# Unnormalised q in the chunk products, Gram products ahead of v, weights in the rows and a gate in five parts

## What was changed

The list of the second layer is reordered: k and beta, then q, then the Gram products, then v and the FIR filters. The Gram and chunk products take q as it is; its norms are computed beside them, and `ro`, now on VectorE, multiplies the output by them. Inverse square roots are taken by a power on GpSimd, in place of Sqrt on ScalarE and a reciprocal. Scatters 0 to 15 go out before the Gram products, 16 to 31 wait for them to end. The mixing weights are computed before the scatters and travel in column 129 of each token row; ScalarE's `y1` scales by them, and `back1` is four wide additions in place of 32 narrow ones. The gate has five parts, the last two of one chunk each.

```diff
+GATES = ((0, 2), (2, 4), (4, 6), (6, 7), (7, 8))
...
-HEAD = ([('pj', 1, 0), ('ds', 1)] + [('scatter1', n) for n in range(0, 32)] + [('pj', 1, 1), ('pj', 1, 2), ('pj', 1, 3), ('lh', 1), ('l2', 1),
-        ('pj', 0, 1), ('pj', 2, 1), ('stack', 1, 2), ('beta',), ('pj', 0, 0), ('pj', 0, 2), ('pj', 0, 3), ('kb',), ('lh', 0), ('l2', 0), ('pj', 2,
-        0), ('pj', 2, 2), ('pj', 2, 3)] + [('stack', 0, n) for n in range(0, 4)] + [('stack', 1, 0), ('stack', 1, 1), ('stack', 1, 3), ('qq',),
-        ('mix',), ('vh',)] + [('gr', n) for n in range(0, 8)] + [('din',)] + [('sub', n) for n in range(2, 16)] + [('dout',)])
+HEAD = ([('pj', 1, 0), ('ds', 1)] + [('scatter1', n) for n in range(0, 8)] + [('pj', 1, 1), ('pj', 1, 2), ('pj', 1, 3),
+        ('lh', 1), ('beta',), ('l2', 1)] + [('scatter1', n) for n in range(8, 16)] + [ ('pj', 0, 0), ('pj', 0, 1), ('pj', 0, 2), ('pj', 0, 3), ('kb',), ('qq', 0)]
+        + [('gr', n) for n in range(0, 8)] + [('scatter1', n) for n in range(16, 32)] + [('din',)] + [('pj', 2, n) for n in range(4)]
+        + [('stack', c, n) for c in range(2) for n in range(4)] + [('qq', 1)] + [('sub', n) for n in range(2, 10)] + [('vh',)]
+        + [('sub', n) for n in range(10, 16)] + [('dout',)])
...
-PLAN = {'fir': (('gr', 7), ('dout',)),
+PLAN = {'fir': (('pj', 2, 3), ('dout',)),
...
- 'gates': (23, 42, 48),
- 'width': (19, 15, 14),
+ 'gates': (23, 42, 48, 55),
+ 'width': (19, 15, 14, 8),
...
-    backs = [("back1", i) for i in range(2 * NT)]
+    backs = [("back1", u, k) for u in range(2) for k in range(2)]
...
     (VectorE)
-                    w.wait_ge(rnorm_ready, x + 1)
-                    own.after(e.reciprocal(rn, rn))
+                    w.wait_ge(rnorm_ready, 1)
...
-                elif k == "qq":
-                    w.wait_ge(norm_ready, 2)
-                    to_heads(qnT, Qh).then_inc(kq_ready, 1)
+                elif k == "qq" and s[1]:
+                    w.wait_ge(q_square, 2)
+                    own.after(to_heads(FL, FS))
+                    settle()
+                    own.after(e.tensor_reduce(qss, v3(FL), AX, ALU.add))
+                    settle()
+                    e.tensor_scalar(qss, qss, 1e-6, None, ALU.add).then_inc(q_norm, 1)
...
+                elif k == "ro":
+                    _, n, u = s
+                    w.wait_ge(q_norm, 2)
+                    w.wait_ge(psum.full(s))
+                    w.wait_ge(psum.full(("bi", 7)))
+                    e.tensor_tensor(c4(DEL)[:, 4 * u:4 * u + 4, n, :], b4(bank(s)[:, 0:128]),
+                                    bc_last(qrn.rearrange("p (b n) -> p b n", n=8)[:, 4 * u:4 * u + 4, n], 32), ALU.mult).then_inc(s_empty(s), 1)
...
-                elif k == "y1":
-                    sorted_out(s, NTL[0] + s[1], 256)
                 elif k == "back1":
-                    n, kk = (list(range(0, NT, 2)) + list(range(1, NT, 2)))[s[1] // 2], s[1] % 2
-                    w.wait_ge(weights_done)
-                    back(s[1], n, kk, z2[:, (48, 32)[kk]:(64, 48)[kk]])
+                    _, u, kk = s
+                    w.wait_ge(d_ya[u][kk], 16)
...
+                    xs = X[:, u:NT:2, :]
+                    e.tensor_tensor(xs, xs, YA[:, kk, u:NT:2, :], ALU.add).then_inc(back_done, 1)
...
     (ScalarE)
-                    w.wait_ge(var_ready, m + 1)
-                    e.activation(q1, q1, ACT.Sqrt).then_inc(rms_ready, 1)
...
+                elif k == "y1":
+                    j = s[1]
+                    J = NTL[0] + j
+                    w.wait_ge(psum.full(s))
+                    w.wait_ge(row_stored(J - 3))
+                    e.activation(YS[J % 3], bank(s)[:, 256:384], ACT.Copy, scale=XR[j % NXR][:, 129:130]).then_inc(s_empty(s), 1)
...
     (GpSimd)
+                    if s[1] == 16:
+                        w.wait_ge(psum.full(("gr", 7)))
...
+                elif k == "l2":
+                    w.wait_ge(ssq_ready, 3)
+                    e.tensor_tensor(rn, ssq, mhalf[:, 0:1].to_broadcast([128, 64]), ALU.pow).then_inc(rnorm_ready, 1)
...
+                elif k == "nm":
...
+                    e.tensor_tensor(q1, q1, half, ALU.pow).then_inc(rms_ready, 1)
```

More of the change, by code:

```diff
@@ L20 @@
 NXR = 10
+GATES = ((0, 2), (2, 4), (4, 6), (6, 7), (7, 8))
+NG = len(GATES)
 ISQ8 = 1.0 / float(np.sqrt(np.float32(8.0)))
@@ L199, in order_two @@
     A += belows + rec
-    gs = [[("ga", m), ("ht", m), ("hid", m, 0), ("hid", m, 1), ("lg", m), ("pr", m), ("cb", m), ("nm", m)] for m in range(4)]
+    gs = [[("ga", m), ("ht", m), ("hid", m, 0), ("hid", m, 1), ("lg", m), ("pr", m), ("cb", m), ("nm", m)] for m in range(NG)]
     fin = [[("fin", u, c) for c in range(2)] for u in range(2)]
@@ L206, in order_two @@
     A[at:at] = [("ha", 0), ("ha", 1)]
-    last = gs[3] + fin[1]
+    last = gs[NG - 1] + fin[1]
     def spread(lo, hi, steps):
@@ L267, in plan_banks @@
         elif s[0] == "ha":
-            psum.plan(("hid", 3, s[1]), 4 + s[1])
-        elif s == ("lg", 3):
+            psum.plan(("hid", NG - 1, s[1]), 4 + s[1])
+        elif s == ("lg", NG - 1):
             psum.plan(s, 6)
-        elif s[0] == "hid" and s[1] == 3:
+        elif s[0] == "hid" and s[1] == NG - 1:
             pass
@@ L432, in build @@
         rs, isc, mhalf = tiny(16), tiny(2), tiny(4)
-        lg, oh, oh2, oh1, ex8 = (tiny(128).rearrange("p (n e) -> p n e", n=NT) for _ in range(5))
+        lg, oh, oh2, oh1 = (tiny(128).rearrange("p (n e) -> p n e", n=NT) for _ in range(4))
         l2 = oh
@@ L437, in build @@
         MX = [tiny(64) for _ in range(2)]
-        zz, zo = [tiny(128) for _ in range(2)], tiny(32)
+        zzf, zo = tiny(256), tiny(32)
+        zz, mixed = [zzf[:, 0:128], zzf[:, 128:256]], zzf[:, 0:144]
+        ex8, gap = mixed[:, 0:128].rearrange("p (n e) -> p n e", n=NT), mixed[:, 128:144]
         own_rows, one_row = tiny(2), tiny(2)
@@ L441, in build @@
         itau, z2, one_col = tiny(1), tiny(64), tiny(1)
+        share = [z2[:, 48:64], z2[:, 32:48]]
         long_w = tiny(116).rearrange("p (i x) -> p i x", i=4)
@@ L444, in build @@
         ssq, rn, be, upd = tiny(64), tiny(64), tiny(64), tiny(64)
+        qss, qrn = MX[1], MX[0]
         St = [KV1[:, 0:256].rearrange("p (b k) -> p b k", b=8), S2]
@@ L468, in last4 @@
         def last4(ap, n):
-            return ap.rearrange("p b (n o) -> p b n o", o=1).to_broadcast([128, 8, 2, n])
+            return ap.rearrange("p b (n o) -> p b n o", o=1).to_broadcast([128, 8, ap.shape[2], n])
         def tokens(n):
@@ L475, in part, with wide @@
         def part(a, m):
-            return fv(a)[:, :, 64 * m:64 * m + 64]
+            lo, hi = GATES[m]
+            return fv(a)[:, :, 32 * lo:32 * hi]
         def part4(a, m):
-            return c4(a)[:, :, 2 * m:2 * m + 2, :]
+            lo, hi = GATES[m]
+            return c4(a)[:, :, lo:hi, :]
+        def wide(m):
+            return 256 * (GATES[m][1] - GATES[m][0])
         en = lambda a: a.rearrange("p (e n) -> p n e", e=8)
@@ L491, in gate_views @@
         def gate_views(m):
-            lv = LGv[:, :, 2 * m:2 * m + 2, :]
+            lo, hi = GATES[m]
+            lv = LGv[:, :, lo:hi, :]
             return lv, lv[:, :, :, 0:3], [lv[:, :, :, 8 + k] for k in range(4)]
@@ L544, in build @@
         xt_pad, diag_ready = sem("xt_pad"), sem("diag_ready")
-        heads_ready, sq_ready, ssq_ready, rnorm_ready, norm_ready = (sem(n) for n in ("heads_ready", "sq_ready", "ssq_ready", "rnorm_ready", "norm_ready"))
+        heads_ready, sq_ready, ssq_ready, rnorm_ready, norm_ready, q_square, q_norm = (sem(n) for n in ("heads_ready", "sq_ready", "ssq_ready", "rnorm_ready", "norm_ready", "q_square", "q_norm"))
         w_clear, pat_ready, filters_ready = sem("w_clear"), sem("pat_ready"), sem("filters_ready")
@@ L668, in _ @@
                 for c in range(4):
-                    w.wait_ge(back_done, 16 * u + 4 * c + 4)
+                    w.wait_ge(back_done, 2 * u + 2)
                     w.wait_ge(psum.empty(("fin", u, c // 2)))
@@ L897, in hidden @@
                 w.wait_all(psum.free(step))
-                for r, src in enumerate((XT[:, :, 3 + 64 * m:67 + 64 * m], part(FS, m), part(FL, m))):
-                    e.matmul(bank(step)[:, :], wf1[:, r, 128 * j:128 * j + 128], src, start=(r == 0), stop=False)
+                lo, hi = GATES[m]
+                for r, src in enumerate((XT[:, :, 3 + 32 * lo:3 + 32 * hi], part(FS, m), part(FL, m))):
+                    e.matmul(bank(step)[:, 0:wide(m)], wf1[:, r, 128 * j:128 * j + 128], src, start=(r == 0), stop=False)
             def products(step, u, parts, n):
@@ L946, in _ @@
                     g = s[1]
-                    w.wait_ge(kq_ready, 3)
+                    w.wait_ge(kq_ready, 2)
+                    for c in range(4):
+                        w.wait_ge(psum.empty(("pj", 0, c)))
                     w.wait_all(psum.free(s))
@@ L1002, in _ @@
                 elif k == "ha":
-                    hidden(3, s[1])
+                    hidden(NG - 1, s[1])
                 elif k == "hid":
```

(111 more changed lines are left out.)

43 lines of the change are left out of this document (11 added, 32 removed).

## The program it belongs to

```python
# B*L = 2048 tokens as 8 sequences of 256, 4 heads of 32, chunks of 32
q, k = l2norm(silu(conv(x@W_q))), l2norm(silu(conv(x@W_k)))
v = silu(conv(x@W_v)); v_b = v*beta; kb = k*beta
att = -(kb @ k.T), strictly lower; forward substitution over its rows; att += I
u, w = att @ v_b, att @ kb
for each chunk i:
    local = tril(q_i @ k_i.T)
    u_adj = u_i - w_i @ S
    o_i = q_i @ S + local @ u_adj        # linear in q_i
    S = S + k_i.T @ u_adj
fs, fl = short FIR (3 taps) of v, long FIR (31 taps) of v
p = gate(x, fs, fl, o)                   # W_fuse1, gelu, W_fuse2, softmax, floor
y = rmsnorm(p0*fs + p1*fl + p2*o + p3*v) @ W_o
# expert layer: each token goes to its two best of 8 experts
out = x + w1*expert_1(x) + w2*expert_2(x)
```

## Baseline

| | |
|---|---|
| median of 3 runs | 666.63 us (664.18 to 667.39) |
| the profiled execution, its own time | 667.33 us |
| its span in the trace | 665.5 us |
| TensorE matmul busy | 523.5 us (79%) |
| TensorE weight load busy | 359.7 us (54%) |
| VectorE busy | 452.9 us (68%) |
| ScalarE busy | 206.4 us (31%) |
| GpSimd busy | 192.6 us (29%) |
| mean granted clock of TensorE | 0.904 |
| chain that ended last | PE 50%, DVE 20%, issue 10%, ACT 4%, SPq 3% |

### One profiled run, no edit

How to read it: one execution, slowest core, us unless ns; L and a number is a source line. 1 busy time by engine, 2 the same in 40 slices (tenths; PEclk the granted TensorE clock), 3 DMA queues, 4 the chain that set the end, 5 groups by cost and what they waited for, 6 DMA issues and landing times.

```text
span 665.5 us, 17796 instructions
## 1 busy us (share of the span) xinstructions
PE 523.5 (79%) x7491; PEld 359.7 (54%) x7491; DVE 452.9 (68%) x927; ACT 206.4 (31%) x369; POOL 192.6 (29%) x161
## 2 busy tenths in 40 slices
PE   5834789888898889874869975976799999789742
PEld 4722567665666666652444435214688877664422
DVE  7698679695969696966457864992145554857965
ACT  2122344443443534350313250101122232333331
POOL 4373120404040404045614871200033322331101
PEclk9967799999999999998769997988589999899775
DMA  8384313131331322201101243242167664524001
GB/s 228 77 243 134 100 57 111 58 110 57 115 108 57 112 84 93 68 10 35 33 0 33 62 109 84 55 113 58 44 189 216 203 204 130 149 64 125 18 17 32
DMA packets 77839, 63.16 MB, mean 95 GB/s; under 512 B 9520, under 2 KB 70864, under 8 KB 77760
## 3 DMA queue, kind: packets, MB, share of 16 engines
q1 hardware_dynamic: 67840, 51.25, 26.6%
q0 software_dynamic: 3296, 7.02, 3.4%
q10 hardware_dynamic: 6624, 3.76, 2.2%
HBM read 44.42 MB, written 12.90 MB: 86 GB/s over the span
## 4 chain that ended last, share of the span: by engine, by line
PE 50%; DVE 20%; issue 10%; ACT 4%; SPq 3%; POOL 2%; DMA 0%; another core or an unknown queue 0%; DVEq 0%; ACTq 0%; POOLq 0%
PE ps L919 7%; PE ps L1037 5%; PE ps L867 5%; PE ps L906 3%; DVE small L1231 3%; SPq L658 3%; DVE small L1194 3%; DVE BIG L1199 3%; PE ps L875 2%; PE ps L935 2%; PE ps L1045 2%; PE ps L762 2%; PE ps L815 2%; PE ps L953 2%; PE ps L793 2%
## 5 line engine op out<-in xcount | busy, mean ns | idle before, releaser
L1826 POOL TENSOR_TENSOR BIG<-BIG,small 128x2048 f32<-128x2048 f32 x14 | 50.8, 3633 | 188.8 <-DVE small L1207 188.8
L1878 POOL DMA_INDIRECT home<-BIG x39 | 37.8, 968 | 135.3 <-DVE BIG L1168 133.3
L1037 PE MATMUL ps<-BIG 128*128 128x128 f32 x312 | 45.7, 292 | 1.6 <-DVE BIG L1168 0.9
L867 PEld LDWEIGHTS ps<-BIG 128*128 128x128 f32 x368 | 44.7, 192 | 3.3
L867 PE MATMUL ps<-BIG 128*128 128x128 f32 x368 | 44.8, 275 | 0.0
L919 PE MATMUL ps<-XT,BIG 128*128 128x512 f32 x96 | 44.1, 619 | 0.0
L1194 DVE TENSOR_REDUCE small<-ps 128x64 f32<-128x1024 f32 x32 | 38.9, 1217 | 6.2 <-PE ps L762 6.2
L1811 POOL DMA_INDIRECT rows<-BIG,small x32 | 36.6, 1145 | 21.0 <-DVE small L1122 11.6
L1037 PEld LDWEIGHTS ps<-BIG 128*128 128x128 f32 x312 | 41.2, 205 | 2.6 <-ACT BIG L1608 1.3
L1664 ACT ACTIVATE BIG<-ps 128x1024 f32<-128x1024 f32 x32 | 31.0, 1021 | 36.6 <-PE ps L815 36.6
L1231 DVE TENSOR_REDUCE small<-ps 128x8 f32<-128x1024 f32 x32 | 37.7, 1216 | 6.8 <-PE ps L793 6.6
(11 more groups left out here) (261 smaller groups left out, 1113.4 us busy)
## 6 DMA issues: line engine op xcount, KB each, us to landing
BIG<-in_w SPq DMA_DIRECT2D x23, 512.0 KB
BIG<-in_w SPq DMA_DIRECT2D x23, 256.0 KB
BIG<-in_wg SPq DMA_DIRECT2D x39, 128.0 KB
BIG<-in_wu SPq DMA_DIRECT2D x39, 128.0 KB
BIG<-in_wd SPq DMA_DIRECT2D x39, 128.0 KB
BIG<-BIG SPq DMA_DIRECT2D x64, 71.4 KB
rows<-BIG SPq DMA_DIRECT2D x3, 936.0 KB
BIG<-rows ACTq DMA_DIRECT2D x39, 72.0 KB
```

Source lines behind the costliest of these rows:

```text
L867: t = e.matmul(bank(step)[:, i:i + 128], WT[j % NWT][:, o + i:o + i + 128], XsT[j % 2], start=False, stop=(i == 384))
L1037: t = e.matmul(bank(s)[:, i:i + 128], WT[(NTL[0] + j) % NWT][:, i:i + 128], XsT[(NTL[0] + j) % 2], start=True, stop=True)
L1826: e.tensor_tensor(v, v, bc_last(zz[i], 16), ALU.mult).then_inc(p_ready, 1)
L1878: e.indirect_dma_start(YSd[1], bass.IndirectOffsetOnAxis(ap=XR[j % NXR][:, 128:129].bitcast(I32), axis=0), YS[J % 3], None).then_inc(d_hom ...
```

## On the chip

The kernel now needs 6.3% more time.

The changed kernel takes 707.85 us (median of 10 runs, 704.68 to 715.6), against 666.86 us for the kernel before on the same chip. The ratio is 1.0633, with a 95% interval of 1.0588 to 1.0678: slower by 6.3%, some 42 us. The ratios in this document leave out runs that lie more than 1.5% above the fastest of their kernel, and so differ a little from the quotients of the medians. The span of its trace is 705.9 us, against 665.5 us.

What follows compares the result with a forecast made beforehand. The prediction took filters waiting on SyncE's stack transfers to delay the inverse from 454.5 to near 466 us: 666.6 + 12 lost - 9 gained in the tail, about 669.5 us, range 659 to 680.

Steps and rivals of the forecast that it cites:

- the tail: From the last gate part to the end: narrower part, dropped Sqrt, wide additions and y1 off VectorE, less an extra part: minus 9.
- the order of the stack transfers: SyncE's one queue: filter 2's first transfer waits for filter 0's end; 28 queued transfers and landing take G+24 to G+44.
- what sets the start of the Gram products: Ahead of the inverse: the k chain on VectorE sets the start; Gram products expected from about 382 to 394 us.
- The length of the filters: Gram products' end G to the inverse: filter 0 ends G+24, filter 1 G+52, filter 3 G+72; before it was G+38.9.
- a last part half as wide: Tail: the last gate part took 27 us from 638.4 to the end; half as wide it saves some 6.
- the dropped Sqrt: Tail, last gate part: the dropped Sqrt and its table load save 1 us.
- fewer additions: Tail: 32 back steps of 0.32 us each become four wide additions, and y1 leaves VectorE: 4 us saved.
- the extra gate part: Tail: the extra gate part costs 2 us.

## Review

### Why the prediction was wrong

The prediction was 669.5 us with a range of 659 to 680; the kernel took 707.85 us. The direction was right and the size was not. Of the 38 us between, 15.5 lie ahead of the inverse (expected at 466 us, begun at 481.5), 2.6 in the stage of inverse and experts, and 20 in the tail, the stretch from the first hidden product of the second gate part to the end: 9 us less were expected there, and it took 10.8 us more.

**The main cause of the loss is the order of the stack transfers, and it was foreseen.** These are the 64 transfers by which SyncE makes the shifted copies of v for the filters. The prediction said that SyncE's one queue would be blocked by the first transfer of filter 2, which waits for filter 0, while filter 1 still lacked 12 of its 16 transfers, and put 20 us between the end of filter 0 and the start of filter 1. The trace shows TensorE idle for 19.6 us there. With only these transfers put in order the kernel took 688.6 us, 18.7 of the 42 us less by the ratios (1.0352 in place of 1.0633). What failed are the steps around this one.

**The first step that failed: what sets the start of the Gram products.** The prediction had them start near 382 us, set by the chain of k on VectorE, and last 12 us. They started at 386.2 us and lasted 16.1 us. The chain was held up by GpSimd: the power over 128x64 elements took 10.56 us, and VectorE waited 10.68 us. The prediction gave this operation no term at all, though GpSimd took the power over 128x4 elements in 1.04 us in the kernel before, eight times. With Sqrt and reciprocal put back for k alone, the Gram products followed the last q projection after 0.8 us in place of 10.0, at 375.1 us, so that without the power the q projections set their start. The kernel then took 698.1 us, 5.8 us less by the ratios, with about 5 us of uncertainty. The idle time also cost clock: behind the 10.0 us of idling TensorE's granted clock was 0.50 of full speed (the level of 1.2 GHz) for the first 6 us of the Gram products, and 1.00 (2.4 GHz) there with Sqrt put back for k. The products took 13.7 to 14.5 us in the three traces without this power and with the hold on the scatters; how much of that is the clock and how much the scatters that the power had delayed into this stretch was not separated.

The Trainium skill, "GPSIMD Engine Reference", section 3.1, measures a two-input tensor_tensor add at about 2.6 cycles per element and keeps ordinary elementwise work on VectorE; at the 1.2 GHz by which it converts cycles this is, by estimate, 2.2 ns per element. GpSimd's multiplications of 512 and 2048 elements in this trace lie around that, at 1.8 to 3.0 ns per element (3.63 us for 2048, 1.06 and 1.54 us for 512). The power does not: (10.56 - 1.03) / 60 gives 159 ns for each further element of a partition.

**The length of the filters was mis-sized.** The prediction had the inverse start 72 us behind the Gram products; it was 79.3 us. Filter 0 began 2.3 us later behind the Gram products than expected and took, with its short filter, 12 us in place of the 10 expected and the 8 of before, with gaps in its issue; filter 1 and the last filter took 9.2 and 10.7 us with their short filters, where 8 each were expected. The filters behind idle stretches ran slower: 64 products took 8.38 and 9.88 us where the four filters of the kernel before took 7.05 to 8.69. The granted clock was 0.64 in the stretch of 430 to 454 us, where TensorE was busy for 4.4 us, and 0.93 there in the kernel before. The gaps in filter 0 go with the scatters that are held back until the Gram products end: without the hold, filter 0 and its short filter took 9.6 us with no gap. So the stage up to the inverse lost 27 us where 12 were forecast.

**The tail had the wrong sign, and this is the largest miss.** The prediction took 9 us off it: 6 for a last part half as wide, 1 for the dropped Sqrt, 4 for fewer additions, less 2 us for the extra gate part. The tail grew from 71.8 to 82.6 us. Three terms were wrong. The power cost VectorE 9.6 us of waiting in the tail, where the prediction booked a gain of 1 us for the dropped Sqrt; with Sqrt and reciprocal put back in the gate alone the tail fell to 76.4 us and the kernel took 701.2 us, 7.9 us less by the ratios. And the extra part cost 11.0 us where 2 were expected, while the narrower last part saved 3.9 us where 6 were expected. This is read from two kernels with the transfers in order and both roots back on ScalarE: four gate parts in place of five took the tail from 76.3 to 69.2 us. In the one with five parts the fourth part's small steps stand on VectorE ahead of the last copies of the recurrence, and TensorE waited 4.09 and 2.19 us for these. The one with four parts also took VectorE's share of the output product two places later in its list; the trace with five parts shows the last of these products waiting for TensorE and not for its place, so the number of parts is the likely cause, but the two were not tried apart. What the wide additions and y1 on ScalarE gave was not tried alone either: with four parts and Sqrt, the tail is 2.6 us shorter than in the kernel before, and the 32 narrow additions of 12.2 us of VectorE have become four of 5.7 us in the changed kernel.

**The sum.** Putting right the transfers, the norm of k and the gate's root together gave 673.5 us, 33.3 us less by the ratios and close to the sum of the three alone (32.4). With the gate in four parts as well, the kernel was level with the kernel before or slightly faster (ratio 0.9915, 0.9873 to 0.9956; 0.996 by the means of all runs). So the reordering by itself is not what lost the time. But it gains little either: without its three faults v and the filters take 58 to 59 us behind the Gram products where the filters alone took 39.0, as v (14.0 us) and its transfers, 0.63 us each on one queue, now lie behind. The inverse began at 451.9 and 448.2 us in these two kernels, against 454.5.

**What worked** is holding back half of the scatters. Without the hold, on top of the three edits, the Gram products took 35.0 us in place of 13.7 and the kernel took 1.0342 of the kernel before, in place of 1.0132.

**What stays open.** The stage of inverse and experts is 0.7 to 6.0 us longer than the 139.2 us of before in the six changed kernels that hold scatters back, and 2.5 us shorter in the one that does not. So the hold may be what lengthens it, but that is one trace of each; whether y1 on ScalarE or the output product on VectorE has a part in it was not tried. Of the 14 us between five and four parts the traces place 8.7 us; 4.9 us lie ahead of all that was edited.

### What to carry to other kernels

When steps of several engines stand in one merged list, read the list once for each queue: a transfer that waits for a later event must stand behind every transfer that this event, or the work next to it, needs. Cost an operation that moves to another engine by a row of that engine with that very operation, scaled to the new size, before leaving it out of the sum. Splitting the last part of a pipeline pays only if its fixed small steps and the queue in front of it are shorter than the width that it saves.

### What the runs showed of the hardware

- GpSimd's power is slow and linear in the elements of a partition: 1.03 us for 4, 1.64 for 8, 2.93 for 16 and 10.56 for 64. VectorE and ScalarE do the same job for 64 in 0.55 us of reciprocal and 0.26 us of Sqrt, beside a table load of 1.28 us.
- After 10.0 us without work TensorE ran the first 6 us of the Gram products at a granted clock of 0.50; where it had idled for 0.8 us, it ran them at 1.00.
- Scatters issued by GpSimd beside a run of small matmuls hold TensorE up at issue. The 512 Gram products took 35.0 us with 16 more scatters beside them and 13.7 us with these held back, at a median of 212 ns for one in both. Where the held-back scatters ran, VectorE's small substitution steps had such gaps too, 3.75 and 4.28 us long in the changed kernel; with the hold taken out the same steps ran without a gap. What the engines lack in these gaps was not tested. VectorE's timeline of the changed kernel:

```profile
418.71 0.26 DVE L1443 TENSOR_REDUCE small<-BIG 128x20 f32<-128x100 f32 x1 [3.75 <-remote]
...
425.92 0.30 DVE L1443 TENSOR_REDUCE small<-BIG 128x24 f32<-128x144 f32 x1 [4.28 <-remote]
```
